# Expert tiles begin two places sooner, two places left free, four expert numbers in one load, gate and end reordered

### Which function is being tuned?

```
xn = layernorm(x)                                  # x is 32 x 256 x 128, 8192 tokens
q, k, v, kg = xn@Wq, xn@Wk*s, xn@Wv, xn@Wg1@Wg2    # 16 heads, keys of 4, values of 8
gate = silu(xn@Wg + bg)
log_gate = log_sigmoid(kg)/16
state = state*exp(log_gate) + k v^T ; o = q.state  # along each sequence of 256 tokens
o = per_head_norm(o); s = (gate*o) @ Wo
top2, weights = top_k(xn@router_w.T, 2), softmax   # 8 experts
ffn = sum of weights * gelu(xn@w1[e])@w2[e]        # over the two experts of each token
out = x + s * silu(ffn)
```

### What does the change do?

Tiles begin at place 6 of step 2. The last place of step 6 and that of step 10 hold no tile, so the 91st tile keeps its place in step 14. The table holds a tile's two numbers side by side, and one load reads four of them for two tiles. The bias of the gate goes to another place: on DVE in steps 1 and 2 from place 0 to place 2, on POOL from the last place of the step before to place 4 of the block's own step (place 0 in step 14), and for the last block from POOL to DVE. The gate's tanh goes from place 2 to place 5 and its product on DVE from place 3 to place 6, but in step 14. At the end DVE adds back blocks 0 and 1 behind the recurrence of the last block, block 1 is gated by POOL and block 13 by DVE, and TensorE, ScalarE and POOL do some pieces in another order.

```diff
-FIRST_STEP = 3
+FIRST_STEP, FIRST_PLACE = 2, 6
+        FREE_PLACES = [8 * (step - FIRST_STEP) + 7 - FIRST_PLACE for step in (6, 10)]
         def units(step, e, ahead):
-            at = 8 * (step - FIRST_STEP) + e + ahead
-            u = UNITS * (at // 8) + at % 8
-            return u if at % 8 < UNITS and 0 <= u < SLOTS else None
+            at = 8 * (step - FIRST_STEP) + e - FIRST_PLACE + ahead
+            u = at - sum(p < at for p in FREE_PLACES)
+            return u if at not in FREE_PLACES and 0 <= u < SLOTS else None
...
-        OWN = (0, 1, FAR, FAR + 1)
+        OWN = (0, FAR - 1, FAR, FAR + 1)
...
 # POOL, step k, place e
+                    if LENT < k and e == (4 if k < FAR else 0):
+                        add_bias(pool, k)
-                    if k == FAR and e == 6:
-                        add_bias(pool, k + 1)
-                    if LENT <= k < FAR and e == 7:
-                        add_bias(pool, k + 1)
...
 # POOL, end
-            for b in LEFT[:4]:
-                gate_back(pool, b, gated_pool)
+            gate_back(pool, LEFT[0], gated_pool)
             gate_out(pool, FAR)
-            for b in LEFT[4:-2]:
+            for b in LEFT[1:7]:
                 gate_back(pool, b, gated_pool)
             gate_out(pool, FAR + 1)
-            for b in LEFT[-2:]:
+            for b in LEFT[7:]:
                 gate_back(pool, b, gated_pool)
...
 # ACT
-                    if 1 <= k and e == 2:
+                    if k == FAR and e == 2:
                         gate_tanh(k)
                     if e in PROJ_SLOTS:
                         copy_proj(k + 1, PROJ_SLOTS.index(e))
+                    if 1 <= k < FAR and e == 5:
+                        gate_tanh(k)
...
 # DVE
-            gate_silu(FAR + 1)
-            add_back(0)
             head_var(FAR)
             past_of(FAR + 1, y_ps[1])
-            add_back(1)
             gated(FAR)
             for i in range(TILES):
                 read_state(FAR + 1, i, late_state[i % 2])
                 sum_keys(FAR + 1, i)
             add_cross(FAR + 1, y_ps[1])
+            add_back(0)
+            add_back(1)
+            head_var(FAR + 1)
             add_back(2)
             add_back(3)
-            head_var(FAR + 1)
-            add_back(4)
-            add_back(5)
             gated(FAR + 1)
-            for b in range(6, blocks):
+            for b in range(4, blocks):
                 add_back(b)
...
 # TensorE
             def read_experts(u):
-                experts[u] = [pe.value_load(expert_at[0:1, i * P + u:i * P + u + 1], min_val=0, max_val=P * (EXPERTS - 1))
-                              for i in range(2)]
+                _, at = nc.values_load_multi_w_load_instructions(
+                    expert_at[0:1, 2 * u:2 * u + 4], engines=[mybir.EngineType.PE], min_val=0, max_val=P * (EXPERTS - 1),
...
+                experts[u], experts[u + 1] = at[0:2], at[2:4]
```

More of the change, by code:

```diff
@@ L41 @@
 PADS = NC + RING + 4
-FIRST_STEP = 3
+FIRST_STEP, FIRST_PLACE = 2, 6
 LENT = 2
-UNITS = 8
 GROUPS = 4
@@ L206, in units, with pair_to_turn @@
         def units(step, e, ahead):
-            at = 8 * (step - FIRST_STEP) + e + ahead
-            u = UNITS * (at // 8) + at % 8
-            return u if at % 8 < UNITS and 0 <= u < SLOTS else None
+            at = 8 * (step - FIRST_STEP) + e - FIRST_PLACE + ahead
+            u = at - sum(p < at for p in FREE_PLACES)
+            return u if at not in FREE_PLACES and 0 <= u < SLOTS else None
+        def pair_to_turn(step, e):
+            if step == FIRST_STEP and e in (FIRST_PLACE - 1, FIRST_PLACE):
+                return e + 1 - FIRST_PLACE
+            if step == FIRST_STEP and e < FIRST_PLACE:
+                return None
+            u = units(step, e, 3)
+            return u // 2 if u is not None and u % 2 == 0 else None
         def last_of_pair(v):
@@ L220, in gla_moe_kernel @@
         FAR = blocks - 2
-        OWN = (0, 1, FAR, FAR + 1)
+        OWN = (0, FAR - 1, FAR, FAR + 1)
         LEFT = tuple(b for b in range(blocks) if b not in OWN)
         def held(b):
-            return (misc_ps[b % 2] if b < 4 else (misc_ps[0], misc_ps[1], y_ps[1], state_ps)[b % 4])
+            return misc_ps[b % 2] if b < 4 else (misc_ps[0], misc_ps[1], y_ps[1], state_ps, h_ps[0])[(b - 4) % 5]
         BY_POOL = (1, 3)
         ROUTE = 33
-        LAST_UNIT_STEP = FIRST_STEP + (SLOTS + UNITS - 1) // UNITS - 1
         block = ctx.enter_context(nc.Block())
@@ L312, in q_of, with gate_of @@
             return q_dec[:, :, :] if b + 1 < blocks else q_dec2
+        def gate_of(b):
+            return (gate[b % 2] if b + 1 < blocks else gate_t)[:, :, :]
         def o_of(b):
@@ L331, in gate_out @@
             wait(eng, go_turned, m)
-            eng.tensor_tensor(go[:, :, :], o_n[:, :, :], gate[m % 2][:, :, :], ALU.mult).then_inc(go_done, 1)
+            eng.tensor_tensor(go[:, :, :], o_n[:, :, :], gate_of(m), ALU.mult).then_inc(go_done, 1)
         def gate_back(eng, b, done):
@@ L648, in hold @@
             def hold(b):
[L650 to L656, removed]
+                if b == 1:
+                    act.wait_ge(cross_added, FAR + 1)
+                elif b == 6:
+                    act.wait_ge(cross_added, FAR + 2)
+                elif b in (7, 8):
+                    act.wait_ge(qs_done, 4 * blocks)
+                elif b >= 2:
+                    act.wait_ge(summed, b - 1 if b < 6 else b - 4)
                 act.activation(held(b)[:, :].rearrange("p (t d) -> p t d", d=P), xs[:, TILES * b:TILES * b + TILES, :],
@@ L665, in _ @@
             keep_go(FAR - 1, turn_ps)
-            keep_attn(FAR - 1, h_ps[1])
             squares(FAR)
-            hold(1)
             turned_query(FAR + 1, y_ps[1])
@@ L671, in _ @@
             head_rstd(FAR)
+            keep_attn(FAR - 1, h_ps[1])
+            hold(1)
+            keep_go(FAR, turn_ps)
+            squares(FAR + 1)
             hold(2)
             hold(3)
-            keep_go(FAR, turn_ps)
-            squares(FAR + 1)
-            hold(4)
             head_ln(FAR + 1)
             head_rstd(FAR + 1)
-            for b in range(5, 10):
+            for b in range(4, 9):
                 hold(b)
             keep_go(FAR + 1, turn_ps)
-            for b in range(10, blocks):
+            for b in range(9, blocks):
                 hold(b)
@@ L867, in slot_table @@
                 dve.tensor_copy(row_at[:, :], route_ps[0:1, 3 * P:4 * P])
-                dve.tensor_copy(expert_at[0:1, 0:P], route_ps[0:1, P:2 * P])
-                dve.tensor_scalar(expert_at[0:1, P:2 * P], route_ps[0:1, 2 * P:3 * P], float(P), None,
-                                  ALU.add).then_inc(table_done, 1)
+                both = expert_at[0:1, :].rearrange("p (u i) -> p u i", i=2)
+                dve.tensor_copy(both[:, :, 0], route_ps[0:1, P:2 * P])
+                dve.tensor_scalar(both[:, :, 1], route_ps[0:1, 2 * P:3 * P], float(P), None, ALU.add).then_inc(table_done, 1)
             def log_gate(b):
@@ L922, in gate_silu @@
                 wait(dve, gate_t_done, b + 1)
-                wait(dve, go_done, b - 1)
-                dve.scalar_tensor_tensor(out=gate[b % 2][:, :, :], in0=gate_t[:, :, :], scalar=1.0, in1=proj[b % 2][:, :, CO:CO + P],
+                wait(dve, go_done, b - 1 if b + 1 < blocks else 0)
+                dve.scalar_tensor_tensor(out=gate_of(b), in0=gate_t[:, :, :], scalar=1.0, in1=proj[b % 2][:, :, CO:CO + P],
                                          op0=ALU.add, op1=ALU.mult).then_inc(gate_done, 1)
@@ L1024, in _ @@
                 for e in range(8):
-                    u = units(k, e, 3)
-                    if u is not None and u % 2 == 0:
-                        keep_slots(u // 2)
+                    if pair_to_turn(k, e) is not None:
+                        keep_slots(pair_to_turn(k, e))
+                    if 1 <= k < FAR and e == 6:
+                        negative_abs(k + 1)
+                        gate_silu(k)
                     if units(k, e, -2) is not None:
@@ L1032, in _ @@
                         silu_of(u // 2)
-                    if 1 <= k < FAR and e == 6:
-                        negative_abs(k + 1)
                     if k == FAR and e == 5:
                         negative_abs(k + 1)
+                        add_bias(dve, k + 1)
                     if 1 <= k and e == 5:
@@ L1052, in _ @@
                         gate_silu(0)
-                    if 1 <= k <= LENT and e == 0:
+                    if k == 0 and e == 0:
+                        add_bias(dve, 0)
+                    if 1 <= k <= LENT and e == 2:
                         add_bias(dve, k)
-                    if 1 <= k and e == 3:
+                    if k == FAR and e == 3:
                         gate_silu(k)
@@ L1062, in _ @@
                         outer(dve, k, 1)
-                    if k == 0 and e == 7:
-                        add_bias(dve, 0)
                     if k == FAR and e == 7:
+                        gate_silu(k + 1)
```

(34 more changed lines are left out.)

### What did one profiled run look like?

The page is one execution under the profiler, slowest core; times in us unless marked ns, Lnnn a source line. Parts: engine busy times, 40 slices in busy tenths (PEclk is TensorE's granted clock), DMA queues, the critical chain, the costliest instruction groups (busy, mean ns, idle before and its releaser), DMA issues.

```text
span 494.3 us, 11449 instructions
## 1 busy us (share of the span) xinstructions
PE 364.4 (74%) x2909; PEld 272.8 (55%) x2909; DVE 350.1 (71%) x807; ACT 277.3 (56%) x608; POOL 306.1 (62%) x340
## 2 busy tenths in 40 slices
PE   0534245565789898989898989899898989875542
PEld 0423122222458676777777776777776767753222
DVE  7986878587676767768584858575767677474995
ACT  1565164424467656675758485747666665744342
POOL 5618877777062838475656648384838474667971
PEclk9999999586999999999999999999999999995875
DMA  5976111233210110212111111111011211011847
GB/s 148 262 210 111 44 44 55 83 114 113 54 33 23 29 50 28 56 31 56 31 53 34 52 33 50 39 41 51 28 56 29 56 28 33 18 34 56 294 124 216
DMA packets 49931, 35.82 MB, mean 72 GB/s; under 512 B 6681, under 2 KB 45345, under 8 KB 49873
## 3 DMA queue, kind: packets, MB, share of 16 engines
q1 hardware_dynamic: 44912, 24.83, 18.4%
q0 software_dynamic: 4960, 10.27, 6.7%
HBM read 16.93 MB, written 18.14 MB: 71 GB/s over the span
## 4 chain that ended last, share of the span: by engine, by line
PE 53%; DVE 15%; issue 14%; POOL 8%; ACT 7%; SPq 1%; DMA 1%; DVEq 0%; POOLq 0%; ACTq 0%
PE y_ps L1239 15%; PE state_ps L1169 10%; PE h_ps L1229 4%; POOL slots L419 3%; PE h_ps L1231 3%; PE h_ps L1230 3%; DVE qs L899 2%; PE misc_ps L1205 2%; PE misc_ps L1107 2%; ACT row L487 2%; PE misc_ps L1265 2%; PE misc_ps L1109 1%; PE misc_ps L1108 1%; PE turn_ps L1212 1%; PE misc_ps L1178 1%
## 5 line engine op out<-in xcount | busy, mean ns | idle before, releaser
L439 POOL DMA_INDIRECT mixed<-silu,slot x91 | 91.9, 1010 | 101.5 <-DVE silu L969 88.5
L1239 PE MATMUL y_ps<-w_sb,h_act 128*128 x728 | 102.7, 284 | 20.6 <-ACT h_act L566 9.5
L1239 PEld LDWEIGHTS y_ps<-w_sb,h_act 128*128 128x128 f32 x728 | 88.4, 191 | 28.0 <-issue 27.5
L959 DVE SCALAR_TENSOR_TENSOR mix<-y_ps,slot,ya 128x128 f32<-128x128 f32 x91 | 31.8, 349 | 76.0 <-ACT ya L571 75.8
L419 POOL DMA_INDIRECT slots<-row,place_u x64 | 64.5, 1007 | 30.8 <-issue 19.0
L1169 PE MATMUL state_ps<-kv,tri 128*128 128x512 f32 x120 | 68.2, 652 | 13.3 <-DVE qs L899 11.6
L566 ACT ACTIVATE h_act<-h_ps 128x512 f32<-128x512 f32 x91 | 54.4, 598 | 31.9 <-PE h_ps L1231 30.2
L506 ACT ACTIVATE proj<-misc_ps 128x448 f32<-128x448 f32 x64 | 34.5, 540 | 58.7 <-PE misc_ps L1109 58.7
L1229 PE MATMUL h_ps<-slot_t,w_hi 128*128 128x128 f16 x364 | 66.0, 219 | 1.5 <-issue 1.0
L1230 PE MATMUL h_ps<-slot_t,w_hi 128*128 128x128 f16 x364 | 65.9, 219 | 0.0
L1231 PE MATMUL h_ps<-slot_t,w_lo 128*128 128x128 f16 x364 | 65.9, 219 | 0.0
(11 more groups left out here) (269 smaller groups left out, 801.8 us busy)
## 6 DMA issues: line engine op xcount, KB each, us to landing
slot<-slots SPq DMA_DIRECT2D x91, 65.5 KB, 1.8
xs<-in_L_attn_inputs_dram SPq DMA_DIRECT2D x32, 128.0 KB, 2.7
out_dram<-xs SPq DMA_DIRECT2D x32, 128.0 KB, 2.0
slots<-pad SPq DMA_DIRECT2D x55, 65.5 KB
back<-mixed SPq DMA_DIRECT2D x7, 256.0 KB, 2.9
mixed<-silu,slot POOLq DMA_INDIRECT x91, 2.3
w_raw<-in_L_ffn_w_dram SPq DMA_DIRECT2D x1, 1024.0 KB, 7.4
w_sb<-in_L_ffn_w_dram SPq DMA_DIRECT2D x2, 512.0 KB, 9.1
```

What stands on the lines that cost most here:

```text
L439: pool.indirect_dma_start(mixed[:, :], bass.IndirectOffsetOnAxis(slot[u % RING][:, TOKEN:TOKEN + 1].bitcast(U32), 0), silu[u // 2 % SILU][ ...
L1239: m = pe.matmul(y_ps[u % 2][:, i * P:(i + 1) * P], h_act[u % 3][:, (2 * i + f) * P:(2 * i + f + 1) * P], w2_sb[f][:, bass.ds(experts[u][i] ...
```

### What were the times without the change?

| | |
|---|---|
| median of three runs | 499.41 us (498.88 to 499.52) |
| profiled execution, its time / its span | 496.19 us / 494.3 us |
| busy of the span: PE, DVE, POOL, ACT | 74%, 71%, 62%, 56% |
| PE busy from 200 to 400 us | 181.7 us of 200, granted clock 1.00 |
| PE busy from 120 to 150 us | 23.4 us of 30, granted clock 0.90 |
| PE busy from 440 to 494 us | 25.1 us of 54 |
| chain that ended last | PE 53%, DVE 15%, issue 14%, POOL 8%, ACT 7% |

### Did it help?

Faster: a run takes 4.4% less time than it did.

The kernel after takes 476.61 us (475.08 to 478.25, four runs) where the kernel before, beside it, takes 499.14 us. The ratio is 0.9563 with a 95% interval of 0.9506 to 0.9621: 22.5 us gained, more than twice the 9.5 us forecast. The profiled execution took 478.25 us, the slowest of the four, with a span of 476.5 us; its counterpart before (span 494.3 us) was on the fast side of that kernel's runs.

A forecast was written before the change was run, and what follows sets the result against it. PE was taken to set the pace in the middle, the chain through DVE, ACT and POOL before step 3 and after the last tile. Gains 1.5 + 2 + 1 + 1.5 + 3.5 = 9.5 us: 499.4 becomes 490.0, range 484.5 to 495.5.

The forecast's parts named there:

- Fewer loads remove the first, and most of it should come back as the second: Middle: PE's 8.3 us "issue" wait ahead of `down` goes, mostly returning as wait for ACT's gelu (9.5 us); 1.5 us gained.
- The tile places: Two free places give back 3.5 to 4 us, two tiles ahead of step 3 cost part of it; net about 2 us.
- The idle fifth: Ahead of step 3: PE idle about a fifth of the time, where the two earlier tiles' work was to go.
- The free places: Two places without a tile in the middle save PE's `up` (0.7 us) and `down` (1.04 us): 3.5 to 4 us.
- The bias in steps 1 and 2: Moving it off place 0 takes 0.67 us off the chain in each step, about 1 us in all.
- The end: Last block's bias on DVE ready sooner, 1.5 us; about 5 us of `add_back` work put behind, 3.5 us gained.
- a part for the stores: At the end, stores bunched nearer the end keep the rest of about 5 us, beyond the 3.5 us gained.
- The way to the other side: Tanh and product ahead of gelu and mix cost 14 us over eleven steps, ending near 504; slower had chance 0.09.

### Why was the prediction right about the direction and wrong about the size?

The direction was right: the kernel became faster, by 22.5 us against 9.5 forecast. That rests in part on luck: the term that carried the gain had been put at 1.5 us, and the tiles' places, counted as a gain, lost time.

**The main cause of the outcome.** Two changes took 2.0 us out of each step, and neither does it alone: the numbers of the experts are loaded without check instructions on TensorE's list, and POOL's addition of the gate's bias no longer stands behind two other POOL instructions while DVE's `silu` waits for them. Ten steps in the middle took 263.7 us before. With the load alone changed they took 258.7 us (the kernel 494.2 us instead of 499.1), with the gate's work alone moved 263.7 us (the kernel 495.9 us), and with everything changed but the places of the tiles 243.9 us (the kernel 471.0 us). Putting POOL's bias alone back into the last of these made the ten steps 256.1 us and the kernel 484.6 us, 13.6 us more.

**The step that failed: "Fewer loads remove the first, and most of it should come back as the second; I count 1.5 us gained."** The first was PE's idle time with no named cause ahead of `down`, 8.3 us, the second its wait for ScalarE's gelu, 9.5 us. This term, 1.5 us, stood for the whole gain in the middle; the ten steps gained 20.2 us. Three things were wrong in it.

First, the price of the loads was read from those 8.3 us. The weight loads' own row on the page before, idle 28.0 us ahead of `down` with 27.5 as "issue", came closer: with the gate's work at its new places, the new loads took 19.8 us off the ten steps. But with the old gate places they took off only 5.0 us, so that row did not give the price of the loads alone either. Taking the checks away made the first half of a step 1.0 us shorter and left the wait for ScalarE in place (9.5 us before, 11.5 us with the load alone changed), as the prediction had said of that wait.

Second, the gate's new places were counted as no gain at all in the middle. The page before had a sign:

```profile
L969 DVE SCALAR_TENSOR_TENSOR silu<-mix_t,mix 128x256 f32<-128x256 f32 (+1 forms) x46 | 38.3, 832 | 0.0
```

The mean of 832 ns hides that most of these 46 took 0.41 us and one in each step about 2.15 us, under one of POOL's `kv` products and the bias:

```profile
297.69 2.15 DVE L969 SCALAR_TENSOR_TENSOR silu<-mix_t,mix 128x256 f32<-128x256 f32 x1
...
297.26 1.07 POOL L302 TENSOR_TENSOR kv<-k_dec,proj 128x512 f32<-128x512 f32 x1
298.28 1.26 POOL L325 TENSOR_TENSOR proj<-proj,bg_all 128x512 f32<-128x512 f32 x1
```

The mean alone is no measure of the gain: in the kernel after it is 852 ns, since one `silu` in a step still stands under POOL's `go` and `kv`. What counts is whether PE waits behind it.

Third, the price of each part was taken as if it did not depend on the other. In the kernel before, TensorE's list was late at the state matmuls anyway, and PE waited only 3.8 us there for DVE. With the loads shortened alone, `silu` began sooner, under three POOL instructions instead of two, and PE waited 14.2 us for DVE: the gain was mostly lost again. With the gate moved alone, DVE was ready sooner and TensorE's list was not.

The Trainium skill, in "SBUF — State Buffer", section "Who interferes with whom", says that a DVE instruction with two SBUF inputs contends with a GpSimd instruction that reads SBUF. By that rule, `silu` (inputs `mix_t` and `mix`) stands while POOL's `go`, `kv` and bias run, and the traces agree: 0.41 us apart from them, 1.8 to 2.0 us where it began under the first of two in a row, 3.0 to 3.2 us under the first of three. The same page ("SBUF: two separate sides") has the side that begins first hold the port for its whole instruction. The traces show more: in the middle of all eight, the long `silu` stood through every POOL tensor instruction that followed without a gap, and ended about 0.3 us after the last. That is not always so. At the end of the kernel before, the last block's gate product (two SBUF inputs as well) ended after 1.37 us, in the middle of POOL's unbroken work, while with the four-number load alone it took 7.21 us beside seven POOL instructions. What decides between the two the runs do not show.

**The tile places: forecast 2 us gained, measured 5.6 us lost.** With the tiles back at step 3 the kernel took 471.0 instead of 476.6 us. That the two tiles fit into idle time of TensorE was the mistake. The idle fifth was read from 120 to 150 us; from step 2's decay on, at 132.7 us, the kernel before has TensorE busy 19.2 us of 21.3. With the tiles back, TensorE was busy 19.7 us of the 21.9 from step 2's decay to step 3's (the decay is a matmul at place 5 of each step); with the earlier tiles it was busy 25.0 of 26.9. That is 5.0 us longer, more than the 3.5 us of matmuls of two tiles. Part of the rest is the clock: the mean granted clock in this stretch was 0.87 with the earlier tiles (at the lower of its two levels, 1.2 instead of 2.4 GHz, for some 7 us) and 0.92 without (some 3.5 us). In another pair of runs, both with the clock at 1.00 there (the gate's work at its old places with the earlier tiles, and two unchecked loads with the tiles from step 3), the difference was 4.0 us. PE's wait of 3.1 us for the first tiles' loads from memory (0.6 us with the old places) lies ahead of step 2's decay. The free places gave 0.4 us in ten steps, not 3.5 to 4. The step behind the second one was short, 22.7 us, but between the two places the tiles stand one place off, and those steps took 25.0, 25.0 and 24.8 us instead of 24.4; `silu` there stands twice, 2.5 and 1.3 us. That both come from the same order is argued from the traces and was not tried by itself.

**The bias in steps 1 and 2: forecast 1 us; in this pair of traces nothing is left of it.** The decay of step 2 came at 132.65 us against 132.68. But the distance from the decay of step 0 to that of step 1 fell from 22.2 to 21.0 us, and it is 21.0 to 21.6 us in all four traces with the bias at its new place against 22.2 to 23.7 us in the four with the old one. In the kernel after, the next step took 21.3 us instead of 20.1, and in it PE waited those 3.1 us for the first tiles' loads from memory. So the term of 1 us fits what the traces show, and the earlier tiles probably took it back, which is argued and not tried by itself.

**The end: forecast 1.5 + 3.5 us, measured 1.7 us from the decay of step 14 on.** The bias did what was said: POOL's keys of step 14 came 4.6 us after that decay instead of 6.2. DVE's norm of the last block came sooner still, 19.9 us after the last decay instead of 26.6, but the order of those pieces had been changed too. From there to the end it took 18.3 us instead of 14.2: the output sums that had been done early were now left for the end (twelve instead of ten behind that norm), where DVE also waited for POOL's products. Most of the gain was given back; the prediction had set aside a part for the stores. One pair of traces measures this end roughly: the old order took 51.0 to 54.1 us over four traces, the new one 49.0 to 50.2.

**The way to the other side did not happen.** It was that tanh at place 5 and the product at place 6 would hold gelu and mix back, 14 us in all. With both there and only POOL's bias at its old place, the first half of a step (from its decay to the next sums of the past) takes 10.1 us, against 10.3 us with all three at the old places: they cost nothing there.

### What carries over to other kernels?

When a group of equal instructions has a mean well above most of its members, find the long ones and look at what the other engines run just then, and at who waits behind them; here a light engine's 1.26 us piece cost 13.6 us in all, because it lengthened an unbroken stretch that DVE stood behind. Look for what stands in TensorE's list in the idle time of the weight loads too, not in that of the matmuls alone, and measure it by the distance between the same matmul in two steps. Where two engines are late at the same instruction, ask what each change gives while the other still holds, before adding terms.

### What did the runs show of the hardware?

- Check instructions behind a register load cost TensorE time: the first half of a step took 11.3 us with two of them behind each load and 10.3 us without, both with two unchecked loads for each tile and with one load of four numbers for two tiles. The rest of the step was limited by DVE in both, so that the loads themselves cost nothing is not shown.
- A DVE instruction of 0.41 us with both inputs in SBUF took 1.8 to 2.0 us when it began under the first of two POOL tensor instructions in a row, and 3.0 to 3.2 us under the first of three, in every ordinary step. DVE's casts from PSUM ran at 0.42 us beside POOL's `k_dec` and `q_dec`.
- Such an instruction does not always stand to the end of POOL's unbroken work: one product of the last block took 7.21 and 7.39 us in two traces, beside seven POOL instructions, and 1.37 and 1.38 us in two others beside the same work.
- Moving two tiles ahead into a stretch where TensorE was busy 19.7 us of 21.9 made that stretch longer by 5.0 us, while dropping one place later took 0.2 us off one step and 1.7 us off another.
